# Attention on one core: the split of q and k spread over three steps, v rounded straight from its bank

**Trace summary.** The page is one execution under the profiler, slowest core; times in us unless marked ns, Lnnn a source line. Parts: engine busy times, 40 slices in busy tenths (PEclk is TensorE's granted clock), DMA queues, the critical chain, the costliest instruction groups (busy, mean ns, idle before and its releaser), DMA issues. The chain is left out here.

```text
span 3430.2 us, 57717 instructions
## 1 busy us (share of the span) xinstructions
PE 3026.6 (88%) x13750; PEld 2186.3 (64%) x13750; DVE 2580.7 (75%) x4834; ACT 1922.4 (56%) x3650; POOL 2145.3 (63%) x2647
## 2 busy tenths in 40 slices
PE   6999999999679989989999989989999999688297
PEld 4677677776446666666666666666666666466186
DVE  6888888887577777777778778778778778465654
ACT  4555555555346666666667666666666666300164
POOL 4565657555437777777777777777778778400154
PEclk9999999999889999999999999999999999799599
DMA  4000100000100000000000000000000000342144
GB/s 136 7 13 1 31 1 25 1 1 13 63 6 12 13 10 10 15 8 14 11 10 14 10 11 14 9 12 12 11 12 12 9 11 9 108 143 104 61 123 90
DMA packets 138666, 100.70 MB, mean 29 GB/s; under 512 B 83936, under 2 KB 115936, under 8 KB 138080
## 3 DMA queue, kind: packets, MB, share of 16 engines
q1 hardware_dynamic: 120160, 74.78, 8.1%
q0 software_dynamic: 7680, 12.72, 1.9%
q10 hardware_dynamic: 10496, 9.51, 0.8%
HBM read 62.76 MB, written 34.21 MB: 28 GB/s over the span
## 5 line engine op out<-in xcount | busy, mean ns | idle before, releaser
L1233 ACT ACTIVATE at_e<-at_ps_s 128x512 f32<-128x512 f32 (+3 forms) x1280 | 675.4, 531 | 495.3 <-PE at_ps_s L1340 454.1
L1138 POOL TENSOR_TENSOR at_e_lo<-at_e,at_e_hi 128x512 fp32r<-128x512 f32 x512 | 699.6, 1374 | 205.5 <-ACT at_e_hi L1237 144.0
L1318 DVE TENSOR_TENSOR at_e_lo<-at_e,at_e_hi 128x512 fp32r<-128x512 f32 (+3 forms) x768 | 519.2, 676 | 117.1 <-POOL at_e_hi L1155 114.6
L1303 DVE TENSOR_REDUCE at_part_max<-at_ps_max 128x1 f32<-128x512 f32 x768 | 516.6, 684 | 100.6 <-PE at_ps_max L1412 93.3
L1412 PE MATMUL at_ps_max<-at_k_hh,at_q_hl 128*128 128x512 f32 (+3 forms) x1280 | 501.4, 409 | 81.9 <-DVE at_part_max L1303 51.6
L1155 POOL TENSOR_SCALAR at_e_hi<-at_e 128x512 fp32r<-128x512 f32 (+3 forms) x768 | 481.6, 627 | 135.4 <-POOL at_e L1151 97.7
L1339 PE MATMUL at_ps_s<-at_q_hl,at_k_hh 128*128 128x512 f32 (+3 forms) x1280 | 480.3, 375 | 45.5 <-ACT at_e_hi L1237 22.1
L1354 PE MATMUL at_ps_o<-at_e_lo,at_v_hi 128*66 128x512 f32 (+3 forms) x1280 | 468.6, 366 | 22.3 <-POOL at_e_lo L1138 14.5
L1351 PE MATMUL at_ps_o<-at_e_hi,at_v_lo 128*66 128x512 f32 (+3 forms) x1280 | 476.0, 372 | 0.5 <-POOL at_e_hi L1155 0.5
L1340 PE MATMUL at_ps_s<-at_q_hm,at_k_lo 128*128 128x512 f32 (+3 forms) x1280 | 471.4, 368 | 0.0
L1352 PE MATMUL at_ps_o<-at_e_hi,at_v_hi 128*66 128x512 f32 (+3 forms) x1280 | 464.1, 363 | 0.0
(11 more groups left out here) (241 smaller groups left out, 5778.2 us busy)
## 6 DMA issues: line engine op xcount, KB each, us to landing
attention_t<-at_o_sb SPq DMA_DIRECT2D x128, 128.0 KB
ro_o_slab<-attention_t SPq DMA_DIRECT2D x8, 2048.0 KB, 11.0
ex_w_up<-in_w_up SPq DMA_DIRECT2D x8, 768.0 KB, 4.1
ex_w_dn<-in_w_dn SPq DMA_DIRECT2D x8, 768.0 KB, 5.9
tm_done<-in_w_in SPq DMA_DIRECT2D x8, 512.0 KB, 4.9
h_mixed<-tm_done SPq DMA_DIRECT2D x8, 512.0 KB, 2.8
la_rows<-h_mixed SPq DMA_DIRECT2D x8, 512.0 KB, 4.6
ro_rows<-h_mixed SPq DMA_DIRECT2D x8, 512.0 KB, 5.2
```

The source lines that it names most:

```text
L1138: pool.tensor_tensor(e_lo[sn % E_RING][:, off:], e[sn % E_RING][:, off:], e_hi[sn % E_RING][:, off:].bitcast(F32), ALU.subtract).then_inc( ...
L1233: act.activation(e[sn % E_RING][:, off:], ps_s[sn % S_RING][:, off:], ACT.Exp, scale=SCALE).then_inc(e_ready.sem, 1)
L1303: dve.tensor_reduce(part_max[:, i, u:u + 1], ps_max[n % MAX_RING][:, 0:w], AX.X, ALU.max).then_inc(max_read.sem, 1)
L1318: dve.tensor_tensor(e_lo[sn % E_RING][:, off:], e[sn % E_RING][:, off:], e_hi[sn % E_RING][:, off:].bitcast(F32), ALU.subtract).then_inc(e ...
```

**Old kernel.**

| what | value |
|---|---|
| median of three runs | 3430.87 us |
| the profiled execution | 3431.96 us, span 3430.2 us |
| attention, from the first to the last rounded exponential | 999.9 to 2940.8 us |
| TensorE busy over the span | 3026.6 us (88%) |
| VectorE, ScalarE, GpSimd busy | 75%, 56%, 63% |
| mean granted clock of TensorE | 0.956 |

**Reference program.**

```python
latent_kv = x @ w_kv_down
kv = latent_kv @ w_kv_up
k, v = (kv[..., :HD], kv[..., HD:])
q = (x @ w_q).reshape(Bx, Tx, N_HEAD, HEAD_SIZE)
att = jnp.einsum('bqhd,bkhd->bhqk', q, k) * HEAD_SIZE ** (-0.5)
att = jnp.where(causal, att, -jnp.inf)
att = jax.nn.softmax(att, axis=-1)
y = jnp.einsum('bhqk,bkhd->bqhd', att, v)
return y.reshape(Bx, Tx, HD) @ w_out
```

**Change tried.**

- The split of a piece had three operations of ScalarE, two of VectorE and one of GpSimd in one step (`split`). They now lie in three steps: `q_round` in the first, `k_round` (two copies) and `q_low` in the second, `k_low` and `q_copy` in the third. The pieces begin at steps 2, 5, 9, 13 of a job with odd `hh` and 0, 2, 7, 12 of one with even `hh`, where all of a piece lay at steps 2, 5, 8, 11 and 0, 2, 4, 6.
- The first units of the row maxima move a step back with them.
- The wait for the last value product of the job before (`pv_done`) becomes a wait for its last scores (`s_full`), on ScalarE, VectorE and the queue that turns the maxima.
- v: ScalarE copied the bank to `v_raw`, GpSimd rounded that into `v_hi`, and VectorE subtracted. Now ScalarE rounds from the bank into `v_hi` and VectorE subtracts from the bank into `v_lo`. TensorE waits for `v_split` in place of `v_drained` before it writes the bank again.

```diff
         k_raw = sb("at_k_raw", [P, T])
-        v_raw = [sb(f"at_v_raw{i}", [P, KPQ, 2, HD]) for i in range(2)]
...
         v_full = steps("at_v_full", NQB)
-        v_drained = steps("at_v_drained", NQB)
         v_rounded = steps("at_v_rounded", NQB)
...
                     at[n + n // 2].append(("proj", n, n // 2 + n % 2 * NQB))
-            first, after = 3 if hh % 2 == 1 else 1, NP + NP // 2
+            after = NP + NP // 2
+
+            begun = (2, 5, 9, 13) if hh % 2 == 1 else (0, 2, 7, 12)
             for c in range(NQB):
-                at[first - 1 + (3 if hh % 2 == 1 else 2) * c].append(("split", c, c))
+                at[begun[c]].append(("q_round", c, c))
+                at[begun[c] + 1] += [("k_round", c, c), ("q_low", c, c)]
+                at[begun[c] + 2] += [("k_low", c, c), ("q_copy", c, c)]
             if projects_values(hh, rnd, runs):
...
-            last = NS - 2
+            first, last = begun[0] + 2, NS - 2
             for n, (i, u) in enumerate(UNITS):
-                s = max(first + n * (last - first) // NU, first + 3 * (i // KPQ))
+                s = max(first + n * (last - first) // NU, begun[i // KPQ] + 2)
                 at[s].append(("max", n, (i, u)))
...
                 sp.wait_ge(max_step.sem, max_step.done(g + 1, c + 1))
-                sp.wait_ge(pv_done.sem, pv_done.done(g - 1))
+                sp.wait_ge(s_full.sem, s_full.done(g - 1))
                 sp.dma_start(max_row[0, cs].rearrange("(t p) -> p t", p=P),
...
         def _(pool):
-            start(pool, [q_hi2, e_masked, e_rounded_pool, e_split_pool, v_rounded])
+            start(pool, [q_hi2, e_masked, e_rounded_pool, e_split_pool])
             pool.memset(mask_qk[:], 0.0).then_inc(zeroed, 1)
...
                 h = (hh + 1) % 2
-                j, jv = rnd * B + (hh + 1) // 2, rnd * B + hh // 2 + 1
-                bv = (hh // 2 + 1) % B
                 hi = slice(h * HD, h * HD + HD)
...
                     for what, n, c in todo[s]:
-                        if what == "split":
+                        if what == "q_copy":
                             cs = slice(c * QB, (c + 1) * QB)
...
                             pool.sem_inc(rounding_begun, 1)
-                        elif what == "v_split":
-                            pool.wait_ge(v_drained.sem, v_drained.done(jv, c + 1))
-
-                            pool.wait_ge(pv_done.sem, pv_done.done(g - 1))
-                            pool.sem_inc(rounding_begun, 1)
-                            pool.tensor_scalar(v_hi[bv][:, c * KPQ:(c + 1) * KPQ, :, 0:HD], v_raw[c % 2][:], 1.0, 1.0,
-                                               ALU.mult, ALU.mult).then_inc(v_rounded.sem, 1)
...
         def _(act):
-            start(act, [proj_drained, v_drained, q_hi, k_hi, k_dup, e_ready, e_rounded_act, o_copied])
+            start(act, [proj_drained, v_rounded, q_hi, k_hi, k_dup, e_ready, e_rounded_act, o_copied])
             act.wait_ge(masks_set, 2)
...
-                            act.wait_ge(v_split.sem, v_split.done(jv, c - 1))
+                            act.wait_ge(pv_done.sem, pv_done.done(g - 1))
                             act.wait_ge(v_full.sem, v_full.done(jv, c + 1))
-                            act.activation(v_raw[c % 2][:], ps_m[:].rearrange("p (t h n) -> p t h n", t=KPQ, h=2),
-                                           ACT.Copy).then_inc(v_drained.sem, 1)
-                        elif what == "split":
+                            act.activation(v_hi[bv][:, c * KPQ:(c + 1) * KPQ, :, 0:HD],
+                                           ps_m[:].rearrange("p (t h n) -> p t h n", t=KPQ, h=2),
+                                           ACT.Copy).then_inc(v_rounded.sem, 1)
+                        elif what == "q_round":
                             cs = slice(c * QB, (c + 1) * QB)
-                            act.wait_ge(pv_done.sem, pv_done.done(g - 1))
+                            act.wait_ge(s_full.sem, s_full.done(g - 1))
+                            act.wait_ge(proj_drained.sem, proj_drained.done(j, 2 * c + 1))
+                            act.activation(q_hl[hn][hi, cs], q_raw[hi, cs], ACT.Copy).then_inc(q_hi.sem, 1)
+                        elif what == "k_round":
+                            cs = slice(c * QB, (c + 1) * QB)
                             act.wait_ge(proj_drained.sem, proj_drained.done(j, 2 * (c + 1)))
-                            act.activation(q_hl[hn][hi, cs], q_raw[hi, cs], ACT.Copy).then_inc(q_hi.sem, 1)
                             act.activation(k_hh[hn][hi, cs], k_raw[hi, cs], ACT.Copy).then_inc(k_hi.sem, 1)
...
                     for what, n, c in todo[s]:
-                        if what == "split":
+                        if what == "q_low":
                             cs = slice(c * QB, (c + 1) * QB)
-                            dve.wait_ge(pv_done.sem, pv_done.done(g - 1))
+                            dve.wait_ge(s_full.sem, s_full.done(g - 1))
                             dve.wait_ge(q_hi.sem, q_hi.done(g + 1, c + 1))
...
                                               ALU.subtract).then_inc(los.sem, 1)
+                        elif what == "k_low":
+                            cs = slice(c * QB, (c + 1) * QB)
                             dve.wait_ge(k_hi.sem, k_hi.done(g + 1, c + 1))
...
                             dve.wait_ge(v_rounded.sem, v_rounded.done(jv, c + 1))
-                            dve.tensor_tensor(v_lo[bv][:, ts, :, 0:HD], v_raw[c % 2][:],
+                            dve.tensor_tensor(v_lo[bv][:, ts, :, 0:HD], ps_m[:].rearrange("p (t h n) -> p t h n", t=KPQ, h=2),
                                               v_hi[bv][:, ts, :, 0:HD].bitcast(F32),
...
                                 if runs:
-                                    pe.wait_ge(v_drained.sem, v_drained.done(rnd * B + (hh - 1) // 2 + 1))
+                                    pe.wait_ge(v_split.sem, v_split.done(rnd * B + (hh - 1) // 2 + 1))
                                 pe.wait_ge(w_qk_in, weights_in(rnd, hh, 32))
...
                                 pe.wait_ge(proj_drained.sem, proj_drained.done(j))
-                            pe.wait_ge(v_drained.sem, v_drained.done(jv, c))
+                            pe.wait_ge(v_split.sem, v_split.done(jv, c))
                             for t in range(KPQ):
```

**After the run.** The edit cost 1.7% of the run time.

| | before | after |
|---|---|---|
| median | 3431.88 us (3425.61 to 3442.81, 4 runs) | 3491.76 us (3489.6 to 3495.53, 4 runs) |
| profiled execution, span | 3431.96 us, 3430.2 us | 3491.99 us, 3490.2 us |
| attention, first to last value product | 998.6 to 2949.4 us: 1950.8 us | 1002.5 to 3010.1 us: 2007.6 us |
| granted clock in attention | 0.99 | 0.98 |

The ratio is 1.0171, with a 95% interval of 1.0149 to 1.0193: the kernel became slower by 1.7%, about 60 us. 56.8 us of it lie in attention, and 3.9 us in the lead-in before its first value product.

The account below looks back on a forecast made before the run. TensorE was taken to bound attention; 26 us from its waits and 20 us from half-clock time, with nothing for v, summed to 46 us faster: likeliest 3385 us, range 3338 to 3428.

Parts of the forecast that it names:

- TensorE is the bound, so only its idle time and clock count: Attention, about 1941 of 3430 us: TensorE busy 235.55 of 252 us, so the end moves only by its idle time and clock.
- TensorE's waits for q's low half, for the banks of the row maxima and for ScalarE's rounded exponentials: Attention: 42.6 us of these waits back in 1600, 52 over the stage; about half turns into other waits, leaving 26.
- Freed from the end of the job before, the first piece no longer stalls: Start of each attention job: its first split operation waits for the job before to end; the change frees it.
- VectorE's wait for the rounded q: In 1600 us of attention VectorE waits 64.0 us for the first of ScalarE's three operations of one split in one step.
- Half of the time at half clock comes back, 20 us: Job boundaries in attention: half clock costs about 2.5 us per pair of jobs, some 39 us in 16 pairs; half goes.
- The 6 us with the clock at 0.50: At a job's boundary TensorE was said to be busy 4.92 of 6 us with the clock at 0.50.
- The v part is worth nothing, as VectorE is not the bound: v's split: a GpSimd operation and VectorE's 40.8 us of waits go, counted as nothing.
- The strongest way to a slower end: v holds the bank, 1.3 us at each piece: v's projection bank: TensorE waits at 64 pieces, 83 us, and the 46 us are lost: 3468 us; chance of slower 0.14.

**Why the prediction was wrong.**

The forecast was 3385 us, 46 us faster; the kernel became 60 us slower.

**The main cause.** The change starts the third and fourth piece of q and k later (steps 9 and 13 in place of 8 and 11 in jobs with odd `hh`, 7 and 12 in place of 4 and 6 in those with even `hh`), and in its three-step form the fourth falls, in odd jobs, among steps in which GpSimd is busy 9.54 and VectorE 8.90 of 11.7 us. With only these starts put back, the changed kernel took 3424.81 us and 0.9956 of the kernel before, against 1.0171 as changed: 74 us. Neither half of it does this alone: the old burst at the late steps, with v as before, cost 0.3% (3448.57 against 3439.28 us), and the spread form at the old steps 1.0% (3424.81 against 3390.45 us, both with v's new part). The prediction read the diff as the same work, spread, and put no price on where the pieces end up.

**How it reaches TensorE.** VectorE's subtraction with both operands in SBUF is held while GpSimd works. At step 16 of the odd jobs the subtraction for the low part of the exponentials (`e_lo`) took 1.77 us and that of q (`q_low`) 1.64, beside 2.96 us of two GpSimd operations, where either takes 0.68 us. TensorE then waited 2.54 us for a bank of the maxima behind them. With the third and fourth `q_low` of those jobs cut to 2 of 512 columns, the fourth still took 1.10 us, where the third, not held, took 0.15, and the kernel took 1.014 of before: at this step the place costs more than the amount. In the even jobs the late pieces lie beside the splits of v, and TensorE's waits are 2.23 us at step 11 and 1.36 us at step 15, the latter for the bank of v. How the 74 us divide between this hold, ScalarE's copies of k beside its exponentials (the wait of 1.5 us at step 12 of the odd jobs, for a rounded exponential) and GpSimd's queue was not separated.

**Point by point.**

- *TensorE is the bound, so only its idle time and clock count.* Right. Attention grew by 56.8 us. TensorE's idle time in it, added up over the steps, went from 144.4 to 167.4 us; time at half clock went from 54.6 to 92.2 us, in which it was busy 47.6 and 85.5 us, so that some 19 us of work are lost. The remaining 15 us aren't listed as idle. A matmul of 512 columns is drawn 0.39 us long, but the next may start 0.23 us behind its start, so a delay of up to 0.16 us shows no gap; that the 15 us lie there is likely, but was not measured.
- *TensorE's waits for q's low half, for the banks of the row maxima and for ScalarE's rounded exponentials (16.2, 39.9 and 19.2 us in 1600 us of attention) come from the burst, and all, half and a third of them come back.* This is the step that failed. They became 9.3, 54.5 and 29.9 us in as long a stretch. The spread moved the collisions and added to them. The prediction took the shorter wait of VectorE for ScalarE to be a gain for TensorE, without asking what VectorE and GpSimd do in the steps into which the operations go.
- *Freed from the end of the job before, the first piece no longer stalls.* Wrong for the most part. TensorE's idle time of 1.30 us at step 1 of the even jobs became 1.15 us at step 2. VectorE's wait for the rounded q, which the prediction took for a sign of the burst, was 64.0 us and is 51.5. Those 51.5 are 13 waits of 4 us at step 3 of the odd jobs, which were there before, and TensorE is idle 0.30 us at that step in either kernel.
- *Half of the time at half clock comes back, 20 us.* Wrong. The 6 us with the clock at 0.50 that it was read from lie at step 7 of an even job, not at a job's end, and the kernel before had 12 such stretches in attention, 54.6 us in which some 24 us of work were lost, not 39. After the change there are 23, with 92.2 us. Of these, 19 begin in or behind the waits at step 11 or 15 of even jobs and at step 16 of odd ones.
- *The v part is worth nothing, as VectorE is not the bound.* Wrong, by 49 us: with v's part alone the kernel took 3390.45 us, 0.9859 of the kernel before. VectorE doesn't bound the average, but TensorE waits for its reductions within a step. Reading from the bank, v's 64 splits took 43.7 us together and none over 686 ns, against 77.6 us and up to 1779 ns, and TensorE's wait for the maxima in attention fell from 49.0 to 24.9 us. A second part of the gain is GpSimd's. In the kernel before it stands for 4.3 to 6.4 us at step 4 of six jobs, each the first of a turn of the loop, and with v's rounding taken from it these pauses are gone. The six jobs gained 5.1 us each, and the seven jobs with `hh` = 2 in the loop 1.8 us, so about 20 of the 49 us hang on the pauses (an estimate, 6 times 3.3). What makes the pauses is open.
- *The strongest way to a slower end: v holds the bank, 1.3 us at each piece.* Such waits exist, but they are 21.7 us in 15 places, not 83 us in 64. They double with the late pieces (10.9 us with the old starts), and with v's part alone they were 4.2 us and the kernel faster. So they are a part of the loss and not its source; the slower end came by another way.

The Trainium skill, page "SBUF — State Buffer", section "Who interferes with whom", says that a VectorE instruction with two SBUF inputs contends with a GpSimd instruction that reads SBUF, that one with at most one SBUF input (outside the 2-port modes) does not, and that the later of the two is blocked until the first is done. The traces agree: 1.77 us against 0.68 for `e_lo`, and no split of v over 693 ns once one of its inputs came from the bank, though 60 of the 64 in the changed kernel ran beside an operation of GpSimd. By that rule the v part would have been priced at 34 us of VectorE's time: the 64 splits took 77.6 us, and at the 684 ns that such a split takes unheld they would take 43.8. Part of that lies in front of a reduction that TensorE waits for.

**What to carry to other kernels.**

When a burst is spread over steps, list for each new step what every engine already does in it; a gentler form in a fuller place cost more here than the burst did (spread at the late steps took 2.2% over spread at the old ones, the burst at the late steps 0.3% over the burst at the old ones). Look for operations of VectorE whose length varies at one size (684 to 1779 ns here): these were held by another engine, and an operand taken from PSUM, which ended that for v, was worth more than VectorE's share of busy time said. Look as well for long pauses of an engine at the head of a loop's turn: six on GpSimd were about 20 of v's 49 us. And take a change of several parts apart before it is kept: this one held a gain of 1.4% (v) inside a loss of 1.7%.

**What the runs showed of the hardware.**

- A VectorE operation with two SBUF operands that meets one of GpSimd can be held until GpSimd's operation ends. In the kernel before, 244 such operations in attention and its lead-in were over 250 ns longer than the shortest of their shape, and each ended its own bare time (the shortest less 130 ns) after the end of a GpSimd operation, within 60 ns. An operation of 64x2 took 1.10 us held and 0.15 us unheld.
- GpSimd's own operations are longer in turn when they meet one of VectorE: for 128x512 `e_lo` takes 1.30 us by the median and up to 1.79, `e_hi` 0.62 and up to 1.15.
- VectorE's reductions from PSUM stayed at 0.67 to 0.70 us beside the same GpSimd work.
- GpSimd stood for 4.3 to 7.2 us at the head of six of the loop's turns in all three traces in which it rounds v, and in none of the others.
- The granted clock fell to half (1.2 in place of 2.4 GHz) in or behind waits of TensorE: in the window of 11.7 us that holds the wait of 2.54 us it was 0.79 in the mean, and 1.00 in the same steps without that wait.
